# A recommendation tower on one core: another order of its head, and the loop over tiles written out

## The edit

- `slots` runs all four tiles as code written out; the slots come in the same order.
- W1: TensorE turns all three pieces at the start, the second one into four other banks; only piece 2 waits, for the banks of piece 0. ScalarE and VectorE work through the three pieces one after the other, ahead of chunk 0's split. Piece 2's load stands ahead of W0's in SyncE's queue.
- Filler matmuls (`warm_up`, 128x512 in bf16 into `x1_ps`, overwritten later): nine ahead of chunk 0's turn, behind a wait for the low parts of pieces 0 and 1; one behind it; two ahead of the selections; three behind the first two of them.
- GpSimd's wait between the gathers of chunk 0 and chunk 1 goes, and so do the waits of pair 1's gathers.
- Chunk 1's turn goes from ahead of the first group to behind the groups of h = 0, and its rows (line 882) from there to behind the groups of h = 2. x0's columns of chunk 0 are made between the sixth and the seventh product.
- The first group waits for x1's high part only, and for the low part ahead of its third matmul; this wait also stands in every later slot.
- In chunk 0 the seven products for chunk 1 move to h = 6 to 15 (from 2 to 15), the split of pair 1 from h = 11 to 14 to h = 12 to 15, its turn from h = 15 and 17 to 16 and 18.

```diff
-PACED_FROM, PACED_BY = 5, 0.6
 
 
 SHIFT_BUFS = 4
 Z0_AT = (2, 4, 7, 9, 12, 14, 15)
-X1_AT = tuple(h + 1 for h in Z0_AT)
...
+FIRST_TURN_AT, FIRST_A_AT = 0, 2
+FIRST_Z0_AT = (6, 8, 10, 11, 13, 14, 15)
+WARM_UPS = (9, 1, 2, 3)
...
-FIRST_SPLIT_AT = (11, 12, 13, 14)
-X0_TURN_AT = (15, 17)
+FIRST_SPLIT_AT = (12, 13, 14, 15)
+X0_TURN_AT, FIRST_X0_TURN_AT = (15, 17), (16, 18)
...
-        w1_banks = v_ps + a_ps
+        w1_banks = [v_ps + a_ps, [pair_ps, x1_ps, turn_ps, s_ps], v_ps + a_ps]
...
-            for k in range(PER_BT + 1):
-                one(0, k)
-            with eng.Fori(1, B // BT - 1) as t:
+            one(0, 0)
+            for t in range(B // BT):
                 for k in range(1, PER_BT + 1):
                     one(t, k)
-            for k in range(1, PER_BT + 1):
-                one(B // BT - 1, k)
             one(B // BT, 1)
...
             sp.dma_start(sel_sb[:, SEL_3:SEL_COLS], sel.bitcast(bf16)[:, SEL_3:SEL_COLS]).then_inc(consts_in, 16)
+            lo, hi = W1_PIECES[2]
+            sp.dma_start(s_sb[:, GG * lo:GG * hi, :], w1[:, GG * lo:GG * hi, :]).then_inc(w1_in[2], 16)
             sp.dma_start(w0_raw[:, 0, :, :], w0a).then_inc(w0_in, 16)
             sp.dma_start(w0_raw[:, 1, :, :], w0b).then_inc(w0_in, 16)
             sp.dma_start(ids_sb[:, :, :], ids).then_inc(ids_in, 16)
             sp.dma_start(table_rows_sb[:, :, :], table_rows).then_inc(ids_in, 16)
-            lo, hi = W1_PIECES[2]
-            sp.dma_start(s_sb[:, GG * lo:GG * hi, :], w1[:, GG * lo:GG * hi, :]).then_inc(w1_in[2], 16)
             sp.wait_ge(first_in[0], 16 * FQ)
...
             for n in range(2):
-                if n == 1:
-                    pool.wait_ge(x0t_ready, 1)
...
-                if isinstance(pair, int) and pair == 1 and step > PACED_FROM:
-                    pool.wait_ge(v_done, 1 + int(PACED_BY * (step - 1 - PACED_FROM)))
...
-            round_w1(0)
-            round_w1(1)
+            for p in range(len(W1_PIECES)):
+                round_w1(p)
             turn_out(0)
+            def rows_out(n):
+                act.wait_ge(a_done, n)
+                nc.scalar.activation(a_sb[:, :], pair_ps[0:3 * F0, :], ACT.Copy).then_inc(a_ready, 1)
...
-                    if h == HALVES - 1 and k == -1:
+                    if 4 * t + k == 0 and h == FIRST_TURN_AT + 1:
                         turn_out(1)
-                    if h == HALVES - 1 and exists(t, k + 2):
-                        act.wait_ge(a_done, 4 * t + k + 3)
-                        nc.scalar.activation(a_sb[:, :], pair_ps[0:3 * F0, :], ACT.Copy).then_inc(a_ready, 1)
+                    if 4 * t + k == 0 and h == FIRST_A_AT + 1:
+                        rows_out(2)
+                    if h == HALVES - 1 and k != -1 and exists(t, k + 2):
+                        rows_out(4 * t + k + 3)
...
             low_w1(0)
+            low_w1(1)
+            low_w1(2)
             dve.wait_ge(pads_ready, 4)
             split_first(0)
...
             def first_pairs():
-                low_w1(1)
...
                 split_first(1)
-                low_w1(2)
...
-                        if p > 0 and n == 0:
-                            pe.wait_ge(w1_lo_ready, 4 * (p - 1) + r + 1)
+                        if p == 2 and n == 0:
+                            pe.wait_ge(w1_lo_ready, r + 1)
...
+            def warm_up(n):
+                for _ in range(n):
+                    nc.tensor.matmul(x1_ps[:, :], sel_sb[:, IDB:IDB + 128], sel_sb[:, 0:COLS], start=True, stop=True)
+            for p in range(len(W1_PIECES)):
+                turn_w1(p)
             pe.wait_ge(consts_in, 32)
+            pe.wait_ge(w1_lo_ready, 8)
+            warm_up(WARM_UPS[0])
             turn_first(0)
+            warm_up(WARM_UPS[1])
...
+                if low_ready:
+                    pe.wait_ge(x1_lo_ready, low_ready)
                 return nc.tensor.matmul(to, low, w_high, start=False, stop=True)
...
-                    if k == -1 and h == HALVES - 2:
-                        turn_first(1)
...
-                    if h == HALVES - 1 and exists(t, k + 2):
...
-                            pe.wait_ge(x1_lo_ready, 4 * t + k + 1)
+                            pe.wait_ge(x1_hi_ready, 4 * t + k + 1)
...
+                    if 4 * t + k == 0 and h == FIRST_TURN_AT:
+                        turn_first(1)
+                    if 4 * t + k == 0 and h == FIRST_A_AT:
+                        pe.wait_ge(x0t_ready, 2)
+                        rows_of_x0(1)
...
+                warm_up(WARM_UPS[2])
                 pe.wait_ge(a_ready, 1)
                 for i in range(2):
                     select(i)
+                warm_up(WARM_UPS[3])
...
                     if i == T0 - 2:
-                        turn_w1(2)
+                        columns_of_x0(0)
```

More of the change, by code:

```diff
@@ L556, in slot @@
                         scale(t, k, s, a_ps[n % 2], A_FIELDS[i], i + 1 if i == GROUPS - 1 else i)
-            slots(act, slot, lambda: round_w1(2))
+            slots(act, slot)
         @block.vector
@@ L766, in wait_x0_turned, with group @@
                 pe.wait_ge(x0t_ready, 2 * (pairs if not isinstance(t, int) else min(pairs, PAIRS)))
-            def group(acc, t, k, s, fields):
+            def group(acc, t, k, s, fields, low_ready=None):
                 lo, hi = fields
@@ L846, in last_block, with columns_of_x0, rows_of_x0 @@
                     mm.then_inc(y_done, 1)
+            def columns_of_x0(k):
+                for s in range(SUBS):
+                    mm = nc.tensor.matmul(turn_ps[:, F0 * s:F0 * (s + 1)], x0t[:, k % 4, 128 * s:128 * s + 128],
+                                          sel_sb[:, SEL_3:SEL_3 + F0], start=True, stop=True)
+                mm.then_inc(x0c_done, 1)
+            def rows_of_x0(k):
+                nc.tensor.matmul(pair_ps[0:3 * F0, :], sel_a, x0t[:, k % 4, :],
+                                 start=True, stop=True).then_inc(a_done, 1)
             def slot(t, k):
@@ L872, in slot @@
                             pe.wait_ge(y_ready, t)
-                        for s in range(SUBS):
-                            mm = nc.tensor.matmul(turn_ps[:, F0 * s:F0 * (s + 1)],
-                                                  x0t[:, (k + 1) % 4, 128 * s:128 * s + 128],
-                                                  sel_sb[:, SEL_3:SEL_3 + F0], start=True, stop=True)
-                        mm.then_inc(x0c_done, 1)
-                    if h == HALVES - 1 and exists(t, k + 2):
+                        columns_of_x0(k + 1)
+                    if h == HALVES - 1 and k != -1 and exists(t, k + 2):
                         pe.wait_ge(x0t_ready, x0t_events(t, k + 2))
@@ L881, in slot @@
                             pe.wait_ge(h2_ready, tile + 1)
-                        nc.tensor.matmul(pair_ps[0:3 * F0, :], sel_a, x0t[:, (k + 2) % 4, :],
-                                         start=True, stop=True).then_inc(a_done, 1)
+                        rows_of_x0(k + 2)
                     if step is not None and step in OUT2_AT:
@@ L959, in slot @@
                     if turns_x0:
-                        part = X0_TURN_AT.index(h)
+                        part = x0_turn_at(t, k).index(h)
                         for d in range(D // 2):
```

37 lines of the change are left out of this document (19 added, 18 removed).

## What the kernel has to compute

```
x0 = e; xk = e; outs = []
for W in (f0, f1, f2):
    z = einsum('bfd,bgd->bfgd', x0, xk).reshape(b, f * g, d)
    cur = einsum('bpd,pm->bmd', z, W)      # m = 128 maps
    outs.append(cur); xk = cur
z = sum over d of concatenate(outs, axis=1)            # [512, 384]
h = relu(concat(z, dense_ctx) @ W_top1 + b_top1)       # 512
h = relu(h @ W_top2 + b_top2)                          # 256
y = h @ W_top3
```

## Where the time went without the edit

| | us |
|---|---|
| median of 3 runs | 719.66 |
| lowest and highest | 719.64, 722.42 |
| the profiled execution | 719.97 |
| its span | 718.2 |

### Its profile

The page is one execution under the profiler, slowest core; times in us unless marked ns, Lnnn a source line. Parts: engine busy times, 40 slices in busy tenths (PEclk is TensorE's granted clock), DMA queues, the critical chain, the costliest instruction groups (busy, mean ns, idle before and its releaser), DMA issues.

```text
span 718.2 us, 12749 instructions
## 1 busy us (share of the span) xinstructions
PE 683.5 (95%) x3569; PEld 493.6 (69%) x3569; DVE 614.5 (86%) x1410; ACT 497.1 (69%) x1663; POOL 254.0 (35%) x247
## 2 busy tenths in 40 slices
PE   3797999999999999999999899999999999999998
PEld 0375677667777877667677677666677787777777
DVE  1678899999998868999999676899999886899990
ACT  3165778777785757868786456877788565787882
POOL 5674726158304516137511603415831000111020
PEclk9799999999999999999999899999999999999999
DMA  7630211203020200303020210110302020030000
GB/s 223 225 85 16 45 52 35 59 13 85 7 85 4 74 20 5 90 2 82 17 73 20 41 58 3 38 54 15 84 8 85 2 71 20 1 90 1 1 2 2
DMA packets 23424, 33.99 MB, mean 47 GB/s; under 512 B 7815, under 2 KB 10615, under 8 KB 22966
## 3 DMA queue, kind: packets, MB, share of 16 engines
q1 hardware_dynamic: 18230, 31.84, 14.5%
q0 software_dynamic: 5120, 1.29, 2.3%
HBM read 9.13 MB, written 0.00 MB: 13 GB/s over the span
## 4 chain that ended last, share of the span: by engine, by line
PE 55%; DVE 22%; issue 11%; ACT 2%; DVEq 1%
DVE sums L683 10%; PE x_ps L920 8%; PE v_ps L776 7%; PE v_ps L778 6%; PE v_ps L777 6%; PE a_ps L776 5%; PE a_ps L778 5%; PE a_ps L777 5%; PE s_ps L890 4%; PE s_ps L979 3%; DVE scaled L626 2%; ACT scaled L452 2%; DVE scaled L616 1%; DVE z_sb L656 1%; DVE sums L672 1%
## 5 line engine op out<-in xcount | busy, mean ns | idle before, releaser
L452 ACT ACTIVATE scaled<-a_ps,x0c 128x128 f32<-128x128 f32 x1216 | 349.2, 378 | 143.5 <-PE a_ps L778 135.9
L683 DVE SCALAR_TENSOR_TENSOR sums<-v_ps,x0c,sums 128x128 f32<-128x128 f32 x768 | 214.8, 341 | 38.2 <-PE v_ps L778 38.2
L776 PE MATMUL v_ps<-w_hi,x_hi 128*128 128x512 f32 x320 | 176.9, 553 | 9.3 <-DVE e_parts L574 4.6
L394 POOL DMA_INDIRECT e_sb<-in_tables,ids_now x140 | 164.4, 1174 | 40.6 <-issue 37.9
L410 POOL TENSOR_TENSOR diag_sb<-x0c,eye_sb 128x320 f32<-128x320 f32 x64 | 61.8, 966 | 328.9 <-PE s_ps L979 328.6
L778 PE MATMUL v_ps<-w_hi,x_lo 128*128 128x512 f32 x320 | 127.1, 397 | 0.0
L777 PE MATMUL v_ps<-w_lo,x_hi 128*128 128x512 f32 x320 | 127.1, 397 | 0.0
L776 PE MATMUL a_ps<-w_hi,x_hi 128*128 128x512 f32 (+1 forms) x320 | 124.4, 389 | 0.0
L777 PE MATMUL a_ps<-w_lo,x_hi 128*128 128x512 f32 (+1 forms) x320 | 123.5, 386 | 0.0
L778 PE MATMUL a_ps<-w_hi,x_lo 128*128 128x512 f32 (+1 forms) x320 | 123.3, 385 | 0.0
L920 PE MATMUL x_ps<-z_sb,w_sb 117*128 117x512 f32 (+1 forms) x210 | 108.2, 596 | 0.9 <-DVE z_sb L656 0.8
(11 more groups left out here) (110 smaller groups left out, 643.6 us busy)
## 6 DMA issues: line engine op xcount, KB each, us to landing
b_sb<-a_sb SPq DMA_DIRECT2D x300, 78.0 KB
w_sb<-in_w SPq DMA_DIRECT2D x1, 2496.0 KB
e_sb<-in_tables,ids_now POOLq DMA_INDIRECT x140
s_sb<-in_w SPq DMA_DIRECT2D x2, 1024.0 KB, 5.3
wt_sb<-in_wt SPq DMA_DIRECT2D x1, 768.0 KB
s_sb<-in_w SPq DMA_DIRECT2D x1, 512.0 KB, 10.1
wt_sb<-in_wt SPq DMA_DIRECT2D x1, 512.0 KB
w_raw<-in_w0a SPq DMA_DIRECT2D x1, 409.5 KB
```

What stands on the lines that cost most here:

```text
L394: pool.indirect_dma_start(out=e_sb[0:rows, i, :], out_offset=None, in_=tables, in_offset=bass.IndirectOffsetOnAxis(ap=ids_now[0:rows, 0, i ...
L452: last = nc.scalar.activation(scaled[:, s % 2, to, j, :], bank[:, j * MAPS:(j + 1) * MAPS], ACT.Copy, scale=x0c[:, k % 4, s, lo + j:lo + j ...
L683: nc.vector.scalar_tensor_tensor(out=sums[:, s % 2, j, :], in0=v_ps[n % 2][:, j * MAPS:(j + 1) * MAPS], scalar=x0c[:, k % 4, s, lo + j:lo ...
L776: nc.tensor.matmul(to, high, w_high, start=True, stop=False)
```

## Expected

The prediction saw only two places that could pay: the head through chunk 0, paced by GpSimd's gathers, and the loop's backward jump. Terms of -6.0 and -4.3 gave -10.3 us, from 719.66 to 709.4 us, range 705.5 to 713.0.

## Measured

Change in run time: -1.7%.

The changed kernel takes 708.82 us (median of 4 runs, 707.5 to 709.72) against 720.48 us of the kernel before beside it (4 runs, 719.64 to 722.42). The ratio is 0.9833, with an interval of 0.9804 to 0.9861: 1.7% faster. The profiled execution took 708.27 us.

What follows compares the result with a forecast made beforehand.

Steps and rivals of the forecast that it cites:

- Jump: Where the loop jumps back, at chunk 9: writing the loop out removes the jump's cost, -6.0 us, bounds -5.7 and -6.3.
- The code written out costs nothing: In the chunks written out: straight code costs nothing the marks show, chunk 13 being not slower than chunk 5; 0 us.
- Gathers unpaced: GpSimd's queue in the head: eleventh gather begins at 16.7 instead of 20.91, and everything behind it moves by 4.2 us.
- Landing of chunk 1's gathers at 30.2: Head, ahead of VectorE's split of chunk 1: gathers land at 34.42 - 4.2 = 30.2, with 0 to 1 us for later landing.
- Landing of chunk 0's gathers at 17.7: Head, ahead of VectorE's split of chunk 0: gathers are there at 17.7, 1.5 us before the turn at 19.29.
- Clock held from 19 to 30: TensorE in the head: granted clock 1.00 from 19 to 30 us, x1's products taking 1.02 us instead of 1.91.
- rival A: Head: fillers don't hold the clock, x1 products stay at 1.2 GHz, chunk 0 gains 3.0 us; 710.7 us, chance 0.18.
- Third matmul of the first group at 32.5 to 33.5: TensorE, start of chunk 0: the matmul needing x1's low part starts then instead of 38.56, 5 to 6 us earlier.
- VectorE reaches pair 1's split as it lands: Chunk 0, h = 12: gathers land at 58.0, VectorE ready at 57 to 58; TensorE waits some 1.5 us at h = 19.
- First mark at 75.3: End of chunk 0: moves by what GpSimd moves, from 79.64 to about 75.3, -4.3 us.
- Chunk 1 gives it back to later copies: Chunk 1, h = 2, a sign of being wrong: VectorE waits for shift transfers, returning chunk 0's gain; no size given.
- Rival B: Chunk 0 also gives back its waits and no clock falls: its end moves by 7.5 instead of 4.3; 706.2 us, chance 0.15.

## Looking back

### Why the forecast came out, step by step

- **Jump, -6.0, bounds 5.7 to 6.3.** Measured -6.27 by chunk 9. Right in mechanism and size: no idle with "issue" near 395 us, and chunks 5, 9 and 13 all last 48.22.
- **"The code written out costs nothing", so nothing but the jump.** Wrong by -1.4 us in chunks 5 to 8 (and 0.3 in chunks 10 to 13). The earlier trace rows had the sign of it: chunk 5 in the loop lasted 0.30 us longer than chunk 13 outside. I took the difference for the uncertainty of the jump's price. It was a term of its own, largest in chunk 6 (40.02 against 39.15), where the three idle stretches behind the split's steps make 0.67 of the 0.87 us (0.23, 0.21 and 0.23, the last ahead of 308.50). In chunk 10, which is the same slot one iteration later, straight code gives the same 0.67 back and loses it again.
- **Gathers unpaced: everything on GpSimd moves by 4.2 us.** The step that was mis-sized. The eleventh gather moved by 3.8 us (20.91 to 17.09, since chunk 0's gathers started 0.4 us later), the twentieth by 3.3 (32.16 to 28.90: one of the ten took 1.49 in place of 0.95), the last of pair 1 by only 1.9 (58.99 to 57.06). Three of pair 1's took 1.67 to 1.93 us where 0.94 is usual, so that its twenty last from 30.52 to 57.06, 1.3 us longer than before (33.77 to 58.99, with three long ones of 1.30, 1.67 and 1.25). The long ones follow VectorE: each of the three after the change starts beside an operation of VectorE with two inputs in SBUF and ends 0.81 us behind the end of one (44.71 behind 43.90, 52.08 behind 51.27, 55.51 behind 54.70). The Trainium skill (SBUF — State Buffer, SBUF: two separate sides) says that such a VectorE operation and a GpSimd instruction that reads SBUF share ports, which the one that starts first holds for its whole instruction. The rows agree with that in part, since other gathers that start beside such an operation are not longer (0.94 us from 46.27, beside one from 45.65 to 46.34). That fewer gathers would meet it and 1 us be won, as the prediction drew from it, did not come true: 1.3 us went the other way. Pair 1's split moved by 2.7 us instead of 4.2. Since VectorE had no wait ahead of it, the gathers needn't have been the last: by the 2.3 us from the last issue to the rows that chunk 0 had before, they were there at about 59.4 (an estimate), just ahead of VectorE at 59.53, and VectorE was late itself, as the next step tells. Without the nine fillers it waits 1.11 us for them, to 59.72.
- **Landing of chunk 1's gathers at 30.2, with 0 to 1 us for a landing amid the bulk load.** The other mis-sized step, and the prediction's own sign of being wrong. The last issue came at 28.90 in place of 28.0, and from there to the split it was 3.91 us (32.81) where it had been 2.26 (34.42 - 32.16), so the landing slipped by 1.65 us. It is so in all eleven kernels with the wait taken away, 3.7 to 4.8 us, and in the three with the wait 2.2 to 2.4, among them the changed kernel with the wait put back (2.36). The bulk load is not over at 29 in the changed kernel: the DMA engines' share is 1.01 from 29 to 30 us and 0.66 from 30 to 31, and the rows are there two microseconds behind that. That the load holds them is likely and was not tried by itself.
- **Landing of chunk 0's gathers at 17.7.** They were split at 18.79. The cost of 0.4 us at most for the nine fillers left this out: they hold up nothing on TensorE, which waits 0.69 us for the split behind them, but cost 0.4 to 1.1 us at the landing.
- **Clock held from 19 to 30.** Only in part. The row of windows has 1.00 to 22.9, then 0.50 for three microseconds; by their durations the nine fillers ran at the half clock before that too, and were over at 19.60, the later of the two ends that the prediction gave (19.7). Of rival A this much was true. The products started at 25.64, not 23.1, and ended at 33.2, not 30.5; ScalarE's copies between turn and selections, behind which the fillers wait as well, are the other part of that.
- **Third matmul of the first group at 32.5 to 33.5.** It came at 35.07, between the forecast and rival A's 35.5. The low part ended 2.6 us later than forecast (35.0 against 32.4), because chunk 1's rows were there at 32.81 in place of 30.2: 0.9 us by the issues and 1.65 by the landing.
- **VectorE reaches pair 1's split as it lands; the turn at h = 18 puts 1.5 us in front of line 882.** Right: no wait ahead of the split at 59.53, and 1.41 us at 76.60; but VectorE's own time was forecast at 57 to 58, and it was late by what the first group was late. What I had not costed is the other edge: with the split a step later and the turn a step later the steps between them stay the same, so TensorE's wait for it stays (2.57 against 2.91), and with it the clock's fall.
- **First mark at 75.3.** 76.60. The split was forecast 1.5 us too early (58.0 against 59.53); the 17.07 us behind it are near the 17.3 that the forecast had kept without pricing them, and the half clock is in them. With the 15.61 us of the kernels whose clock held the mark would have been 75.14 (59.53 + 15.61), and the forecast 75.3 right by luck.
- **Chunk 1 gives it back to later copies.** It did not; it was 0.6 us shorter. Why wasn't separated: over the versions of both kernels it lies between 36.46 and 38.46.

A term that the forecast didn't have at all is the clock at the start of chunk 0: the kernel before has 0.60 granted from 39 to 43 us, the changed kernel 1.00 from 34 to 41, and four versions of it have the fall again. What it is worth in the mark wasn't separated.

So the sum was -10.3 and the marks gave -11.6: 1.3 too much in the head, 2.0 too little behind it (0.3 at the jump, 1.4 and 0.3 in the loop's other chunks), and 0.6 in chunk 1. The total was nearer than its parts, by luck: two errors of opposite sign stood against each other. Rival B was nearest in its mechanism to the kernels with the split earlier, but its 7.5 us needed the gathers out of the way, and they were not.

### What to carry to other kernels

Compare sister iterations in and outside a loop one by one, not only across its backward jump: a small difference between sisters that otherwise agree to 0.05 us is a term of its own. How much of it comes back has to be looked for in every iteration: here it was 1.4 us in the first one's four chunks and 0.3 in the second one's three behind the jump. Where a chain is paced by one queue, price the last thing on that queue, since what runs beside it can take back part of what an earlier start gave. Where transfers are moved into a bulk load, price their landing too, and not only their issue. And put a producer one step further ahead of TensorE where it can be had, because a wait of 2.5 us may cost the clock behind it as well, and the wait alone doesn't show that.

### Not expected of the hardware

- The recorded clock can be wrong. In the kernel without fillers two products took 1.91 us each between 24.5 and 28.5, twice what they take at 2.4 GHz, while the window says 1.00. The same holds for the nine fillers of the changed kernel (0.45 us each under a record of 1.00, 0.23 at full clock in the earlier trace rows), so a matmul's duration is the better witness:

```profile
24.50:28.50 4.00, 4.00 (x7) 1.62 (x6) 1.38 (x2) 0.00 (x0) 3.09 (x4) 1.00 0.95 363
```

- Landing of indirect gathers beside matmuls: 2.3 us behind the start of the last issue without fillers in that stretch, 2.7 to 3.4 with nine. For chunk 1, whose last issue falls into the bulk load when nothing holds it back: 3.7 to 4.8 us, against 2.2 to 2.4 behind the load.
- A VectorE operation of two inputs can be stretched threefold beside GpSimd. In the changed kernel the same step takes 0.42 us in chunk 6 and 1.27 in chunk 10, where GpSimd's gather and its following operation lie beside it (timelines of VectorE, then GpSimd):

```profile
281.40 0.42 DVE L649 TENSOR_TENSOR sums<-sums 128x256 f32<-128x256 f32 x1
...
447.56 1.27 DVE L649 TENSOR_TENSOR sums<-sums 128x256 f32<-128x256 f32 x1
```

```profile
446.88 0.90 POOL L401 DMA_INDIRECT e_sb<-in_tables,ids_now  x1 [0.30 <-issue]
447.80 0.73 POOL L417 TENSOR_TENSOR diag_sb<-x0c,eye_sb 128x320 f32<-128x320 f32 x1
```

  It goes with 0.8 us of chunk 10 (39.98 against 39.15 for chunk 6), so these two sisters of the changed kernel differ although both are straight code. In the other kernels with the loop written out chunk 10 is as long where the operation takes as long (39.96 us with 1.25 for the operation, loop alone written out), shorter where it takes 0.67 (39.78, turn put back) and longer where it takes 1.55 (40.48, without fillers). In the kernel before it takes 0.41 at this place, so the straight code meets GpSimd there and the loop doesn't. That the neighbour causes it was not tried by itself.
